# VectorE's walks at two chunks a turn, GpSimd waiting for stored rows, and SyncE fetching the node numbers in the scores' walk

## What was changed

VectorE's loops take two chunks a turn instead of four, twice as many turns, in every walk but gb; the last two turns of a summing walk stand outside the loop. In g1 the wait for a stored chunk moves from VectorE to GpSimd, in front of the next gather into that buffer, and the fetches of node numbers move from ScalarE to SyncE, each behind a store, with a wait for `free`. The counting and ranking beside l0 keep their number and come in the first chunk of every turn.

```diff
--- before.py
+++ after.py
@@ -501,13 +501,30 @@
             sp.dma_start(gat_tab.rearrange("(b p) f -> p b f", p=P), A3).then_inc(s_stored, 16)
 
             wk = walks["g1"]
-            with sp.Fori(0, NIT) as i:
+            for u in range(RING):
+                sp.sem_inc(kept[u], 16)
+            def node_row(c, u):
+                sp.dma_start(ROWI[:, u * CE:(u + 1) * CE],
+                             dst_rows[bass.ds(c * CE, CE)].rearrange("(o e) -> o e", o=1)
+                             .to_broadcast([P, CE])).then_inc(row_in[u], 16)
+
+            def save_chunk(i, last_):
                 for u in range(RING):
+                    c = RING * i + u
                     hold(sp, wk.gathered[u], 16 * CT * (i + 1))
-                    sp.dma_start(gat_rows[bass.ds(RING * i + u, 1)].rearrange("o p f -> p (o f)"),
+                    sp.dma_start(gat_rows[bass.ds(c, 1)].rearrange("o p f -> p (o f)"),
                                  G[:, u * CT * XW:(u + 1) * CT * XW]).then_inc(kept[u], 16)
+                    if not (last_ and u >= 1):
+                        hold(sp, wk.free, c + RING)
+                        node_row(c + 3, (u + 3) % RING)
+
+            for u in range(3):
+                node_row(u, u)
+            with sp.Fori(0, NIT - 1) as i:
+                save_chunk(i, False)
+            save_chunk(NIT - 1, True)
             for u in range(RING):
-                sp.wait_ge(kept[u], 16 * NIT)
+                sp.wait_ge(kept[u], 16 * NIT + 16)
 
             def edge_row(c, u):
                 hold(sp, walks["ga"].free, c + 1)
@@ -588,9 +605,11 @@
                                             in_offset=bass.IndirectOffsetOnAxis(ap=IDX[:, k:k + 1], axis=0),
                                             ).then_inc(wk.gathered[u], 16)
 
-            def walk(name, table, width):
+            def walk(name, table, width, saved=False):
                 with pool.Fori(0, NIT) as i:
                     for u in range(RING):
+                        if saved:
+                            hold(pool, kept[u], 16 * i + 16)
                         gather(walks[name], RING * i + u, u, table, width)
 
             def list_batch(i, k):
@@ -624,7 +643,7 @@
             pool.wait_ge(placed, 1)
             list_batches(0, LISTED_EARLY)
             pool.wait_ge(s_stored, 32)
-            walk("g1", gat_tab, XW)
+            walk("g1", gat_tab, XW, saved=True)
             list_batches(LISTED_EARLY, LISTED_BESIDE)
             pool.wait_ge(walks["gb"].added, NCH + 2)
             list_batches(LISTED_BESIDE, NT // (2 * BATCH))
@@ -942,12 +961,6 @@
             wk = walks["g1"]
             first_indices(wk, SRCF)
 
-            def row(c, u):
-
-                act.dma_start(ROWI[:, u * CE:(u + 1) * CE],
-                              dst_rows[bass.ds(c * CE, CE)].rearrange("(o e) -> o e", o=1)
-                              .to_broadcast([P, CE])).then_inc(row_in[u], 16)
-
             def mask(u, b):
                 return nc.scalar.activation((EQ if u % 2 == 0 else SCR)[:, :], ROWI[:, u * CE:(u + 1) * CE], ACT.Square,
                                             bias=NODE[:, bass.ds(b, 1)], scale=float(FAR))
@@ -963,8 +976,6 @@
                     c = RING * i + u
                     if not (last_ and u == RING - 1):
                         first_mask(c + 1, (u + 1) % RING, 16 * (i + (1 if u < RING - 1 else 2)))
-                    if not (last_ and u >= 1):
-                        row(c + 3, (u + 3) % RING)
                     if not last_:
                         hold(act, wk.gathered[u], 16 * CT * (i + 1))
                         next_indices(wk, SRCF, i, u)
@@ -977,8 +988,6 @@
                         hold(act, more_max_ready, before + more + 1)
 
             act.wait_ge(s_node, 1)
-            for u in range(3):
-                row(u, u)
             first_mask(0, 0, 16)
             with act.Fori(0, NIT - 1) as i:
                 scores(i, False)
@@ -1383,16 +1392,19 @@
                                 hold(dve, wk.more_sums, before + w + 1)
                                 add(b, p).then_inc(wk.more_added, 1)
 
+                turn = RING if two else 2
+                turns = NCH // turn
+
                 def chunks(i, last_, beside=None, first_=False):
-                    for u in range(RING):
-                        c = RING * i + u
+                    for u in range(turn):
+                        c = turn * i + u
                         p = u % 2
                         if two:
                             prepare(c, u, last_)
                             if not (first_ and u == 0):
                                 add_chunk(c - 1, (u - 1) % RING)
                             ahead(i, c, u, last_)
-                        if not (last_ and u == RING - 1):
+                        if not (last_ and u == turn - 1):
                             if sets == 2:
                                 read(c + 1, 1 - p, table)
                             onehots(c + 1, block_values((u + 1) % sets)[2], 1 - p, weights, column).then_inc(wk.onehot, 1)
@@ -1423,12 +1435,14 @@
                         chunks(j, False)
                 start = 0
                 for n, beside, after in () if two else parts:
-                    with dve.Fori(0, n) as j:
+                    with dve.Fori(0, 2 * n) as j:
                         chunks(j + start, False, beside and (lambda i, u, j=j, beside=beside: beside(j, u)))
                     if after:
                         after()
-                    start += n
-                chunks(NIT - 1, True)
+                    start += 2 * n
+                if not two:
+                    chunks(turns - 2, False)
+                chunks(turns - 1, True)
                 if two:
                     add_chunk(NCH - 1, RING - 1)
                 all_added(wk, 2, table)
@@ -1524,16 +1538,13 @@
             step(v.tensor_copy(BUCKET, BEFORE.bitcast(I32)))
             step(v.memset(ONES, 1.0))
 
-            def bucket(j, u):
-                return 2 * j + u // 2
-
             def same_bucket(k):
                 return v.tensor_scalar(SAME, BUCKET, KCOL[:, bass.ds(k, 1)], None, ALU.is_equal)
 
             def count(j, u):
 
                 if u % 2 == 0:
-                    k = bucket(j, u)
+                    k = j
                     hold(dve, counted, 2 * k + 1)
                     same_bucket(k).then_inc(counted, 1)
                     hold(dve, counted, 2 * k + 2)
@@ -1667,15 +1678,14 @@
                 v.tensor_tensor(dest, dest, SMALL[:, at:at + HEADS], ALU.max).then_inc(done, 1)
 
             def maxima(i, last_):
-                for u in range(RING):
-                    c = RING * i + u
+                for u in range(2):
+                    c = 2 * i + u
                     hold(dve, scores_row, c + 1)
                     hold(dve, mask_ready, c + 1)
                     reduce(u, (u % 2) * HEADS, chain1)
                     more, before, first = block_values(u % 2)
-                    if not (last_ and u == RING - 1):
+                    if not (last_ and u == 1):
                         read(c + 1, 1 - u % 2)
-                    hold(dve, kept[u], 16 * (i + 1))
                     larger(first, (u % 2) * HEADS, chain1, c + 1, max_ready)
                     with others(u % 2):
                         with dve.Fori(0, more) as w:
@@ -1685,9 +1695,9 @@
                     dve.nop(nofuse=True).then_inc(wk.free, 1)
 
             read(0, 0)
-            with dve.Fori(0, NIT - 1) as i:
+            with dve.Fori(0, NCH // 2 - 1) as i:
                 maxima(i, False)
-            maxima(NIT - 1, True)
+            maxima(NCH // 2 - 1, True)
             dve.wait_ge(max_ready, NCH)
             more, before, first = blocks(NCH - 1)
             hold(dve, more_max_ready, before + more + 1)
```

## The computation

```python
edge_index = jnp.stack([src, dst])
h = jnp.maximum(_layernorm(x), 0.0); x = x + L0(h)   # hyperbolic layer around segment_sum(xt[s], r)
h = jnp.maximum(_layernorm(x), 0.0); x = x + L1(h)   # graph attention, below, then 25 spiking steps
h = jnp.maximum(_layernorm(x), 0.0); x = x + L2(h)   # per edge type: sums of x[src] by dst, of x[dst] by src
h = jnp.maximum(_layernorm(x), 0.0); x = x + L3(h)   # two graph convolutions, each segment_sum(h[s] * norm, d)

# the attention of L1
e = leaky_relu(a_src[src] + a_dst[dst], 0.2)
e_max = segment_max(e, dst)
e_exp = exp(e - e_max[dst])
denom = segment_sum(e_exp, dst)
out = segment_sum(xw[src] * (e_exp / (denom[dst] + 1e-16))[:, :, None], dst)
```

## The kernel as it stood

| what | before |
|---|---|
| time, median of 3 | 8472.37 us |
| profiled execution: time / span | 8470.24 us / 8468.5 us |
| GpSimd busy | 5951.4 us (70%), 5941 instructions |
| VectorE busy | 3836.2 us (45%), 9319 instructions |
| TensorE matmul busy | 4181.7 us (49%) |
| ScalarE busy | 1442.0 us (17%) |
| granted TensorE clock, mean | 0.573 |
| gathers, row_tab (l0, l3a, l3b) | x2496, mean 988 ns |
| gathers, gat_tab (g1) | x832, mean 945 ns |
| gathers, typed_tab (l2) | x832, mean 989 ns |
| gathers, typed_b_tab (l2b) | x832, mean 997 ns |
| g1: store of a chunk, issue to landing | 264 KB, 2.4 us |

### One profiled run, no edit

The page is one execution under the profiler, slowest core; times in us unless marked ns, Lnnn a source line. Parts: engine busy times, 40 slices in busy tenths (PEclk is TensorE's granted clock), DMA queues, the critical chain, the costliest instruction groups (busy, mean ns, idle before and its releaser), DMA issues.

```text
span 8468.5 us, 119263 instructions
## 1 busy us (share of the span) xinstructions
PE 4181.7 (49%) x20120; PEld 3507.7 (41%) x20121; DVE 3836.2 (45%) x9319; ACT 1442.0 (17%) x3265; POOL 5951.4 (70%) x5941
## 2 busy tenths in 40 slices
PE   1344442455556777434555554444444445354453
PEld 1344332355555666202444444444434444344442
DVE  5434557466665555896222222222233333433335
ACT  1000001122223555674000000000000000100000
POOL 0677778777777773585777777777757777477774
PEclk7555555777776666556555555555555555555555
DMA  1211111455554444002222221111112221121211
GB/s 38 56 51 49 44 45 28 99 133 135 134 134 107 104 102 104 23 1 71 65 64 65 63 58 50 51 50 51 50 53 52 52 52 53 45 52 52 53 52 48
DMA packets 364743, 548.66 MB, mean 65 GB/s; under 512 B 124118, under 2 KB 217130, under 8 KB 364666
## 3 DMA queue, kind: packets, MB, share of 16 engines
q0 software_dynamic: 186368, 330.08, 15.9%
q1 hardware_dynamic: 148346, 190.56, 7.7%
q10 hardware_dynamic: 29952, 27.28, 1.3%
HBM read 448.36 MB, written 99.13 MB: 65 GB/s over the span
## 4 chain that ended last, share of the span: by engine, by line
issue 26%; PE 24%; DVE 17%; POOL 13%; DVEq 9%; DMA 5%; ACT 3%; ACTq 1%; SPq 0%; POOLq 0%
PE PS L713 20%; POOL GATHERED L587 12%; DVEq L308 3%; DVE OH L1341 3%; DVE H L1658 2%; DVE OH L1335 2%; DVEq L312 2%; DMA GATHERED<-row_tab,IDX 2%; PE PS L779 1%; POOL list_dram L607 1%; DMA GATHERED<-gat_tab,IDX 1%; DVE T L1125 1%; DVE EX L1578 1%; DMA GATHERED<-typed_b_tab,IDX 1%; DVEq L54 1%
## 5 line engine op out<-in xcount | busy, mean ns | idle before, releaser
L713 PE MATMUL PS<-GATHERED,OH 128*128 128x128 f32 (+1 forms) x10240 | 2582.1, 433 | 2851.2 <-DVE OH L1335 891.3
L713 PEld LDWEIGHTS PS<-GATHERED,OH 128*128 128x128 f32 x10240 | 2251.7, 324 | 3240.7 <-issue 1474.8
L587 POOL DMA_INDIRECT GATHERED<-row_tab,IDX x2496 | 2465.3, 988 | 1160.8 <-issue 921.8
L607 POOL DMA_INDIRECT list_dram<-REC_NOW,PLACE_NOW x832 | 1007.4, 1211 | 287.5 <-issue 248.7
L587 POOL DMA_INDIRECT GATHERED<-typed_tab,IDX x832 | 822.7, 989 | 313.9 <-issue 234.7
L587 POOL DMA_INDIRECT GATHERED<-typed_b_tab,IDX x832 | 829.2, 997 | 261.3 <-issue 222.2
L587 POOL DMA_INDIRECT GATHERED<-gat_tab,IDX x832 | 786.6, 945 | 254.8 <-issue 230.7
L779 PE MATMUL PS<-IDENT,GATHERED 128*128 128x128 f32 x3328 | 599.9, 357 | 503.1 <-DMA GATHERED<-gat_tab,IDX 362.1
L779 PEld LDWEIGHTS PS<-IDENT,GATHERED 128*128 128x128 f32 x3328 | 539.4, 187 | 563.4 <-issue 563.3
L1341 DVE TENSOR_SCALAR OH<-IOTA,DSTF,WF 128x128 f32 x2048 | 581.8, 357 | 412.4 <-issue 394.3
L1357 DVE TENSOR_TENSOR X<-X,PS 128x128 f32 x512 | 147.0, 287 | 1290.2 <-PE PS L713 1290.2
(11 more groups left out here) (264 smaller groups left out, 4003.9 us busy)
## 6 DMA issues: line engine op xcount, KB each, us to landing
gat_rows<-GATHERED SPq DMA_DIRECT2D x208, 264.0 KB, 2.4
GATHERED<-gat_rows SPq DMA_DIRECT2D x208, 264.0 KB
GATHERED<-row_tab,IDX POOLq DMA_INDIRECT x2496, 2.5
ROWI<-dst_rows ACTq DMA_DIRECT2D x208, 128.0 KB
ROWI<-dst_rows SPq DMA_DIRECT2D x208, 128.0 KB
list_dram<-REC_NOW,PLACE_NOW POOLq DMA_INDIRECT x832
GATHERED<-gat_tab,IDX POOLq DMA_INDIRECT x832
GATHERED<-typed_tab,IDX POOLq DMA_INDIRECT x832, 2.5
```

Of the source, the lines that this page charges most:

```text
L587: pool.indirect_dma_start(out=rows, out_offset=None, in_=table, in_offset=bass.IndirectOffsetOnAxis(ap=IDX[:, k:k + 1], axis=0),).then_inc ...
L607: pool.indirect_dma_start(out=list_dram, out_offset=bass.IndirectOffsetOnAxis(ap=PLACE_NOW[:, now + t:now + t + 1], axis=0), in_=REC_NOW[: ...
L713: last = mm(bank(to + p)[:, 0:r.shape[1]], onehots_(p, t), r, start=(t == 0), stop=(t == CT - 1))
```

## Expected

The prediction took GpSimd's gathers to set the pace in the walks touched, with VectorE's and ScalarE's savings in g1 as slack. It added 12 us of drawn-out gathers to 8472 us: 8484 us, range 8450 to 8515.

## On the chip

New time over old: 1.0025, so close to no change.

The changed kernel takes 8493.89 us, the median of 17 runs (8478.92 to 8505.03), against 8472.19 us for the kernel before (17 runs, 8462.42 to 8484.07). The ratio is 1.0025, with a 95% interval of 1.0018 to 1.0033: slower by 21.7 us.

The account below looks back on a forecast made before the run.

Parts of the forecast that it names:

- The scores' walk was predicted at 0 us either way: g1: waits and fetches taken from VectorE and ScalarE are slack, GpSimd's new wait asks for an older store; 0 us.
- the 437 waits for a buffer that VectorE gives free: Read as g1's: 136.2 us is 0.31 us a time, the same 0.30 us gap as anywhere.
- Drawn-out gathers as the way to a loss: l0, l2, l2b: one-hots behind added jumps come later and draw out gathers; 12 us counted, full 47 us gives 8519.
- all 156 new jumps: 52 more jumps in each of l0, l2 and l2b, up to 0.3 us each: 47 us.
- a quarter: Share of the 47 us counted, 12 us, because a drawn-out gather shifts the following ones away from the next collision.
- gb keeps its loop: gb, whose loop the change leaves alone, was given no term in the sum.
- The chances: Whole kernel: faster 0.25, within 0.2% 0.42, slower 0.33.
- The prediction's way to faster: A shorter loop jumps back in less time, so collisions at the 52 old jumps shrink too; some 8445 us.

## Afterwards

### Why the prediction was right, and where its sum fell short

The main cause of the loss of 21.7 us (8472.19 to 8493.89 us, ratio 1.0025) is that VectorE's two-chunk turns put twice as many one-hots behind a jump, and that these draw out GpSimd's gathers, which set the pace of the walks l2 and l2b: from first to last gather these take 1081.1 and 1086.3 us for 1075.0 and 1081.5 us, 10.9 us more, all of it in the gathers' durations. After the change 203 one-hots of the two walks stand behind a jump and draw gathers out by 0.19 us each on average; before it 103 did, by 0.18 us, and the one-hots without a jump draw them out by 0.12 us each in both kernels. With their code at several places, two chunks a turn were always slower in these walks: 2159.3 to 2167.5 us for both together in four traces, against 2138.2 to 2156.8 us in four with four chunks. With one-hots in these two walks that don't hold gathers up, both kernels took the same time there (1051.9 and 1040.3 us with four chunks, 1051.5 and 1039.3 us with two), and the loss fell from 21.7 to 11.6 us. The second cause is the spiking loop, untouched by the change: VectorE's code ahead of it became shorter, it came to lie elsewhere, and its six turns took 371.5 us for 365.7 us, 5.8 us more. The rest, about 5 us, isn't assigned. The two traces have 4.2 us of it in l0, but five traces of each kind put l0's share at some 2 us, and no experiment isolated it.

- **The scores' walk was predicted at 0 us either way, and was.** Its gathers took 1040.2 us before and 1040.0 us after. GpSimd's new wait for stored rows was never the one that held it longer than the ordinary 0.3 us between gathers, and the waits and fetches taken from VectorE and ScalarE were slack. One reading behind this term was of the wrong row: the 437 waits for a buffer that VectorE gives free are those of the summing walks, and the scores' walk has a row of its own, `POOL GATHERED L587 <- DVEq L1685: 17.4, 57, 0.3`, which is 0.31 us a time as well. The scores' walk of the change alone made the kernel 9.6 us faster, but through its shorter code: l2b fell to 1065.1 us, and moving the later code of the kernel before to the same place within a block of 256 instructions, with the scores' walk untouched, gave 9.9 us as well.
- **Drawn-out gathers as the way to a loss: right in kind, with a size that was a guess.** The prediction took 0.4 us for the delay of a one-hot behind a new jump, 0.3 us for the gather beside it, so 47 us if all 156 new jumps cost that, and counted a quarter, 12 us. The delay was 0.30 us (1.13 us of gap for 0.83). With 100 more one-hots of l2 and l2b behind a jump, gathers were drawn out by 10.4 us more, 0.10 us for each jump, where the sum had 0.075 us (a quarter of 0.3). The reason given for the quarter, that a drawn-out gather shifts the following ones away from the next one-hot, is not what the traces show: one-hots without a jump draw out gathers by as much as before. The price is small because such a one-hot costs 0.12 us without a jump too, and 0.19 us behind one. l2 and l2b lost 10.9 us for the 7.8 us that the sum had for them, and l0 some 2 us for 3.9 us. That these make 13 us for 12 us is luck, since no row spoke for a quarter. Removing the collisions altogether in l2 and l2b made the kernel before 64.7 us faster, so they cost far more than the change added. The Trainium skill, "SBUF — State Buffer", section "Who interferes with whom", has it that an operation on two tensors, both in SBUF, contends with GpSimd's reads; the trace agrees, with a gather of 1.40 us that starts in such a one-hot and one of 1.02 us that starts in one-hots with a single tensor input (0.94 us is the ordinary gather).
- **"gb keeps its loop" was taken to mean that nothing happens between g1 and l2.** That step failed. The sum had no term for code that moves. At each jump back of the spiking loop (358 instructions a turn in the trace) VectorE stands still: 2.2 us in front of the turn's first operation in both kernels, and in the changed one 1.25 us for 0.21 us in front of the second, 1.0 us more. Inside the loop's stretch the instruction queue moved 33 packets of about 8 KB, in either kernel. With instructions that are only jumped over, the changed kernel's loop was moved to where it fits: 3 packets, neither pause, six turns in 353.3 us for 371.5 us, and the kernel fell by 22.1 us against the kernel before (from +21.7 to -0.4 us), 18.2 us of them in this loop. The Trainium skill, "Runtime: NRT & Kernel Launch", section "Instruction fetch mechanics", says that a taken branch to a target outside a window of two pages forces a fetch by DMA; the trace agrees, by these packets.
- **The chances.** Slower by over 0.2% had 0.33, less than no change with 0.42, with 8484 us as the likeliest. Of the 9.9 us that are missing from it 5.8 us are the spiking loop, which the sum had at nothing, and about 1 us the gathers; the rest isn't assigned. That the time came out so near the sum is in part luck: code that was only moved took the changed kernel to 8465.88 us, with no loss left (ratio 0.9997), and the sum priced no such thing. The prediction's way to faster, a jump that takes less time in a shorter loop, was there but small: in l2b the gap behind a jump fell from 1.25 to 1.13 us.
- **That the effects add up.** Summing walks with two chunks alone took as long as before (-1.4 us): l2 and l2b lost 10.0 us, and the spiking loop happened to land where it fits and gained 12.4 us. Had only this run been made, it would have cleared the walks.

What stays open: which places let the spiking loop fit (256 instructions behind a fitting place it did not, and six turns took 373.2 us), and why a move of the code by 107 instructions changes l2b by 13.5 us with four chunks a turn (7.1 us of it at the some 50 one-hots behind a jump, which draw gathers out by 14.1 us in all at one place and 7.0 us at the other) and by 0.3 us with two, whose l2 and l2b together took 8.1 us less after a move by 256 (2159.3 for 2167.4 us). A jump and a mere delay of the one-hot were not told apart: three extra semaphore increments in place of the jump cost l0 7.4 us and l2 9.4 us but gave l2b 10.1 us, and moved the code as well.

### What to carry to other kernels

Where GpSimd's gathers set the pace, an operation of VectorE that reads two tensors in SBUF can delay the gather that starts while it runs (up to 1.46 us for 0.94 us here), so look at when the two start, and not only at how long VectorE is busy; the same one-hots with a scalar operand were worth 0.8% here (8398.27 us for 8462.95), against 0.25% for everything the change did. Before a difference of a few tenths of a per cent is given to an edit, look for loops in other stages whose turns changed length though their code did not, and for the packets of the instruction queue: here the sum of two halves of the change (-1.4 and -9.6 us) and the whole (+21.7 us) differ by more than either.

### What was not expected of the hardware

- The place of a long loop's code on VectorE sets its turn: 58.9, 60.9, 61.9 or 62.2 us for the same source, with 31 to 33 instruction packets in the whole kernel where it fits (58.9 us) and 62 to 67 where it doesn't.
- Short loops feel their place too: l2b took 1081.5 us and, with the code moved by 107 instructions, 1068.0 us, with 2 instruction packets in the walk in either case. Why is open.
- Four one-hots of 128 x 128 with one tensor input took 0.87 us together, where 357 ns apiece in the group of the l3 walks had suggested 1.4 us. That mean can't be multiplied: the durations overlap (2048 of them kept VectorE busy for 581.8 us, 0.28 us each), and those one-hots also take a weight. One operation on two tensors for all four took 0.69 us.
- Of a gather and a two-tensor one-hot that start close together it isn't always the gather that is held up: one that started 0.04 us into the one-hot kept its 0.94 us, and the one-hot took 0.77 us for 0.69 us. Two gathers that started 0.05 and 0.12 us into one took 1.46 and 1.40 us.
